# Scores two quads ahead, queries seven heads ahead, and a new order of work on ScalarE and VectorE

## The edit

The scores are made two quads ahead of the loop (`SOON`) where it was one, the queries seven where it was six, and the swap of query halves takes its buffer by the job's own number. In ScalarE's quad the exponentials stand before the output highs. In VectorE's quad the pieces of the recurrence stand before the output lows and the additions. The absorption of a group's query weights moves one quad forward, with what reads it.

```diff
@@ -74,9 +74,10 @@
 WAVE_STARTS = (4, 18)
 MCOL = 128 + 2 * QR2 + KVLR + 2 * DR
 VCOL = KVLR + D
-LEAD = 6
-FIRST_BANKS = (4, 5, 6, 7, 4, 6)
-FIRST_FREE = (0, 0, 0, 0, 1, 3)
+LEAD = 7
+SOON = 2
+FIRST_BANKS = (4, 5, 6, 7, 4, 6, 5)
+FIRST_FREE = (0, 0, 0, 0, 1, 3, 2)
 Y_SLOTS = (2, 3)
 FCOL = 2 * KT * 128 + D
 STAGES = 2
@@ -536,9 +537,9 @@
             for n in range(NQ):
                 c, k = n // BQ, n % BQ
                 if n + LEAD < NQ:
-                    swap_halves(n + LEAD, n % 2)
+                    swap_halves(n + LEAD, (n + LEAD) % 2)
                 if c == 0:
-                    if k % BC == 2 and k // BC + 2 < NG:
+                    if k % BC == 1 and k // BC + 2 < NG:
                         grp = k // BC + 2
                         sp.wait_ge(mw_done, 2 * grp + 2)
                         if grp + 1 < NG:
@@ -717,12 +718,12 @@
                     scale_probs(n)
                 if n + LEAD - 1 < NQ:
                     take_sine(n + LEAD - 1)
-                ahead = n + 11
+                ahead = n + LEAD + 5
                 if ahead % BC == 0 and BQ <= ahead < NQ:
                     load_mw(ahead // BQ, ahead % BQ // BC)
                 if c and k % BC == 0 and n < NQ:
                     load_wo(c, k // BC)
-                if c == 0 and k % BC == 1 and k // BC + 2 < NG:
+                if c == 0 and k % BC == 0 and k // BC + 2 < NG:
                     for i in range(2 * (k // BC + 2), 2 * (k // BC + 3)):
                         rot_parts(i, i)
                 if c == NCH - 1 and k == 6:
@@ -903,7 +904,8 @@
             recurrence_constants()
             for job in range(HG, LEAD):
                 take_query(job)
-            negative_max(0)
+            for n in range(SOON):
+                negative_max(n)
 
 
             wave = Linked(dve, wave_chain)
@@ -1111,22 +1113,22 @@
                     invert_sums(n)
                 if n + LEAD < NQ:
                     take_query(n + LEAD)
-                if n + 1 < NQ:
-                    negative_max(n + 1)
+                if n + SOON < NQ:
+                    negative_max(n + SOON)
                 for w, part in wave_parts(DVE_MID_SLOTS, n):
+                    dve_part(w, part)
+                if c == 0 and k % BC == 3:
+                    wo_low(k // BC)
+                if c == 0 and k % BC == 0 and k // BC + 2 < NG:
+                    for i in range(2 * (k // BC + 2), 2 * (k // BC + 3)):
+                        mw_low(i, i, bank(ABSORB_BANK)[:, 4 * KVLR * (i % 2):])
+                for w, part in wave_parts(DVE_SLOTS, n):
                     dve_part(w, part)
                 if n > 1:
                     outputs_low(n - 2)
-                if c == 0 and k % BC == 3:
-                    wo_low(k // BC)
-                if c == 0 and k % BC == 1 and k // BC + 2 < NG:
-                    for i in range(2 * (k // BC + 2), 2 * (k // BC + 3)):
-                        mw_low(i, i, bank(ABSORB_BANK)[:, 4 * KVLR * (i % 2):])
                 for m in range(KT):
                     if k % BC == Y_SLOTS[m] and BC <= n < NQ:
                         add_outputs(n // BC - 1, m)
-                for w, part in wave_parts(DVE_SLOTS, n):
-                    dve_part(w, part)
 
             for m in range(KT):
                 add_outputs(NCH * NG - 1, m)
@@ -1332,17 +1334,17 @@
                     probs_out(n - 2)
                 if c == 0 and k % BC == 3:
                     wo_high(k // BC)
-                if c == 0 and k % BC == 1 and k // BC + 2 < NG:
+                if c == 0 and k % BC == 0 and k // BC + 2 < NG:
                     for i in range(2 * (k // BC + 2), 2 * (k // BC + 3)):
                         mw_high(i, bank(ABSORB_BANK)[:, 4 * KVLR * (i % 2):])
                 if c == NCH - 1 and k == 6:
                     high_piece(0)
                 for w, part in wave_parts(ACT_SLOTS, n):
                     act_part(w, part)
+                if n + 1 < NQ:
+                    exponentials(n + 1)
                 if n > 1:
                     outputs_high(n - 2)
-                if n + 1 < NQ:
-                    exponentials(n + 1)
 
             act.wait_ge(y_added, TOTAL)
 
@@ -1605,7 +1607,18 @@
             pe.wait_ge(cast_set, 1)
             for job in range(HG, LEAD):
                 queries(job)
-            scores(0)
+            for n in range(SOON):
+                scores(n)
+
+            def absorb_group(grp):
+                pe.wait_ge(raw_m_in, 16 * (grp + 1))
+                pe.wait_ge(mwl_set, 2 * grp)
+                now(pe, wol_set, grp - 2)
+                for i in range(2):
+                    absorb_queries(2 * grp + i, bank(ABSORB_BANK)[:, 4 * KVLR * i:])
+
+            pe.wait_ge(qt_set, HG + 1)
+            absorb_group(2)
 
 
             def variances(w, i):
@@ -1702,8 +1715,8 @@
                 c, k = n // BQ, n % BQ
                 if n + LEAD < NQ:
                     queries(n + LEAD)
-                if n + 1 < NQ:
-                    scores(n + 1)
+                if n + SOON < NQ:
+                    scores(n + SOON)
                 for w, part in wave_parts(PE_SLOTS, n):
                     pe_part(w, part)
                 if n == NQ + 1:
@@ -1720,13 +1733,8 @@
                     pe_part(w, part)
                 if c == 0 and k % BC == 2:
                     absorb_outputs(k // BC)
-                if c == 0 and k % BC == 0 and k // BC + 2 < NG:
-                    grp = k // BC + 2
-                    pe.wait_ge(raw_m_in, 16 * (grp + 1))
-                    pe.wait_ge(mwl_set, 2 * grp)
-                    now(pe, wol_set, grp - 2)
-                    for i in range(2):
-                        absorb_queries(2 * grp + i, bank(ABSORB_BANK)[:, 4 * KVLR * i:])
+                if c == 0 and k % BC == BC - 1 and k // BC + 3 < NG:
+                    absorb_group(k // BC + 3)
 
             for m in range(KT):
                 project_outputs(NCH * NG - 1, m)
```

## The computation

```python
q = rms_norm(hidden_states @ q_a_w, q_a_ln_w) @ q_b_w      # 32 heads, 128 + 64 wide
c_kv, k_rot = ckv[..., :KVLR], ckv[..., KVLR:]             # 64 + 64 wide
kv = rms_norm(c_kv, kv_a_ln_w) @ kv_b_w
scores = (einsum('bqhd,bkhd->bhqk', q_pass, k_pass) + einsum('bqhd,bkd->bhqk', q_rot, k_rot)) * scale
p = softmax(where(causal, scores, min), axis=-1)
out = einsum('bhqk,bkhd->bqhd', p, v).reshape(B, S, NH * DV) @ o_w
x = x + out
x = x + wkv(time_decay, time_first, layernorm(x), ctx)     # a scan over the 128 tokens
x = x + moe(layernorm(x))
```

## The kernel as it stood

| what | value |
|---|---|
| median of 3 runs | 1081.14 us (1081.01 to 1082.44) |
| profiled execution, its own time | 1082.88 us |
| its span in the profile | 1081.1 us |
| TensorE (PE) busy, share of the span | 950.8 us, 88% |
| TensorE weight loads (PEld, overlap PE) | 719.1 us, 67% |
| VectorE (DVE) | 687.3 us, 64% |
| GpSimd (POOL) | 562.8 us, 52% |
| ScalarE (ACT) | 498.0 us, 46% |

### Profiler output for the unedited kernel

The page is one execution under the profiler, slowest core; times in us unless marked ns, Lnnn a source line. Parts: engine busy times, 40 slices in busy tenths (PEclk is TensorE's granted clock), DMA queues, the critical chain, the costliest instruction groups (busy, mean ns, idle before and its releaser), DMA issues.

```text
span 1081.1 us, 17493 instructions
## 1 busy us (share of the span) xinstructions
PE 950.8 (88%) x5345; PEld 719.1 (67%) x5345; DVE 687.3 (64%) x1389; ACT 498.0 (46%) x1691; POOL 562.8 (52%) x533
## 2 busy tenths in 40 slices
PE   5999699999998979998988998997879699789976
PEld 3757567677766757676756765765666577578765
DVE  1255666666678787778787769778436766244431
ACT  1212255555554545554554554554544634244440
POOL 1111545555566667766685668576458554133330
PEclk8978899999998999998998999999989899899998
DMA  9996166465523523432442363342113122033327
GB/s 284 243 243 180 41 194 210 142 220 159 158 79 103 149 87 98 145 102 84 120 132 84 103 175 104 96 124 54 30 52 98 34 62 67 0 91 92 93 81 233
DMA packets 79354, 130.97 MB, mean 121 GB/s; under 512 B 10624, under 2 KB 47936, under 8 KB 79264
## 3 DMA queue, kind: packets, MB, share of 16 engines
q1 hardware_dynamic: 62800, 82.76, 28.1%
q0 software_dynamic: 16464, 47.10, 13.9%
HBM read 71.98 MB, written 41.06 MB: 105 GB/s over the span
## 4 chain that ended last, share of the span: by engine, by line
PE 51%; POOL 16%; DVE 13%; issue 12%; ACT 4%; DMA 3%; SPq 0%; DVEq 0%; POOLq 0%; ACTq 0%
PE ps L1410 47%; POOL qa L639 5%; POOL p L644 3%; PE ps L1528 2%; DVE qt L852 2%; DVE nmax L858 2%; ACT p L1259 2%; DMA qs<-qt 2%; PE ps L1801 1%; DVE qa L849 1%; DVE ps L1092 1%; POOL hs L689 1%; PE ps L1825 1%; DVE oTl L870 1%; POOL e2b L665 1%
## 5 line engine op out<-in xcount | busy, mean ns | idle before, releaser
L644 POOL TENSOR_TENSOR p<-p,pinv 128x512 f32<-128x512 f32 x128 | 133.0, 1039 | 205.2 <-DVE pinv L865 204.7
L1259 ACT ACTIVATE p<-ps,nmax 128x128 f32<-128x128 f32 x512 | 180.8, 367 | 115.2 <-DVE nmax L858 113.0
L639 POOL TENSOR_TENSOR qa<-qa,qs 128x512 f32<-128x512 f32 x128 | 163.2, 1275 | 48.6 <-DMA qs<-qt 48.4
L1410 PEld LDWEIGHTS ps<-ka,qa 128*128 128x128 f32 x1024 | 139.7, 198 | 3.7
L1410 PE MATMUL ps<-ka,qa 128*128 128x128 f32 x1024 | 138.5, 279 | 0.0
L1273 ACT ACTIVATE oTh<-ps 128x256 fp32r<-128x256 f32 x128 | 49.1, 384 | 187.1 <-PE ps L1410 187.1
L1410 PE MATMUL ps<-qn1h,mw 128*128 128x512 f32 x256 | 115.2, 450 | 11.4 <-DVE mw L772 6.9
L849 DVE TENSOR_TENSOR qa<-ps,rope 128x512 f32<-128x512 f32 x128 | 87.1, 681 | 50.8 <-PE ps L1410 50.3
L1410 PE MATMUL ps<-pT,ckv 128*64 128x256 f32 x512 | 85.6, 413 | 30.4 <-ACT pT L1266 30.2
L1259 ACT ACTIVATION_READ_ACCUMULATOR p<-ps,nmax 128x1 f32 x512 | 105.0, 205 | 0.0
L1410 PE MATMUL ps<-oTh,wo 128*128 128x512 f32 x256 | 99.2, 428 | 1.7 <-DVE oTl L870 0.9
(11 more groups left out here) (230 smaller groups left out, 1972.4 us busy)
## 6 DMA issues: line engine op xcount, KB each, us to landing
mw<-mws POOLq DMA_DIRECT2D x24, 1024.0 KB, 5.6
hs<-hrow SPq DMA_DIRECT2D x64, 258.0 KB, 8.7
qs<-qt SPq DMA_DIRECT2D x256, 64.0 KB
wo<-wos POOLq DMA_DIRECT2D x24, 512.0 KB, 4.1
mws<-mw SPq DMA_DIRECT2D x8, 1024.0 KB, 8.1
raw_m<-in_head SPq DMA_DIRECT2D x8, 896.0 KB, 6.2
raw_v<-in_head SPq DMA_DIRECT2D x8, 640.0 KB, 6.0
rows<-hs SPq DMA_DIRECT2D x39, 129.0 KB, 2.1
```

The source lines that it names most:

```text
L639: pool.tensor_tensor(query, query, qs[:, job % 2, :], ALU.subtract).then_inc(q_set, 1)
L644: pool.tensor_tensor(p[:, n % 3, :, :], p[:, n % 3, :, :], pinv[:, n % 3, :].unsqueeze(2).to_broadcast([128, HG, S]), ALU.mult).then_inc(s ...
L1259: last = act.activation(p[:, n % 3, hd, :], bank(S_BANK + n % 2)[:, hd * S:hd * S + S], ACT.Exp, bias=nmax[:, n % 2, hd:hd + 1], accum_out ...
L1410: return pe.matmul(out, lhsT, rhs, start=start, stop=stop, **kw)
```

## Measured

Run time went up by 1.0%.

The changed kernel takes 1092.0 us (median of 4 runs, 1089.4 to 1095.2) where the kernel before takes 1081.1 us beside it: a ratio of 1.010, with a 95% interval of 1.0072 to 1.0129. The change makes the kernel slower by 11 us. The profiled execution took 1089.44 us, its span is 1087.6 us.

The account below looks back on a forecast made before the run. It took TensorE as nearly full after absorption, with its largest wait over 300 to 790 us for ScalarE's copy of the transposed probabilities. 1081 - 18 (waits removed) + 5 (late values and projections) = 1068 us, range 1056 to 1080.

Parts of the forecast that it names:

- The seventh query keeps the distances: Query chain from projection to sine to scores: distances unchanged, so TensorE's 8.5 us wait for finished queries stays.
- Nothing could be won between 250 and 300 us: After absorption of the head weights: TensorE is busy 49.90 of 50 us, so nothing can be won there.
- some 60% was to go: TensorE's waits for ScalarE's copy of transposed probabilities, 300 to 790 us: of 30.2 us some 60% goes, 18 us.
- About 5 us were to be given back: VectorE's output lows and additions behind the recurrence pieces: about 5 us lost for late values and projections.
- The way named to the other side: Output lows behind long recurrence pieces stop the next weighing, say 1 us in 30 quads: 1093 us; slower overall 0.18.
- The start was to be about even: Kernel start, with one more query, score and absorbed group: about even.

## Looking back

### Why the prediction was wrong

Forecast were 1068 us and a gain; measured were 1092.0 us and a loss of 11 us. The main cause is a stall in the stretch where TensorE was full. The first scores of a group of four heads now follow the group's last query after two short quads, and in that gap GpSimd issues the 1 MB load of the absorbed weights, beside the swap of halves (two 64 KB transfers) that finishes this query. With the load issued one quad later and nothing else altered, the changed kernel took 1078.7 us, 13.3 us less; the waits for queries between 228 and 350 us fell from 10.3 us to 1.0 us, and quads 24 to 39, which had gone from 74.2 us to 86.2 us, took 76.5 us.

- The step that failed was this: "The seventh query keeps the distances from projection to sine to scores as they were, so the wait of 8.5 us stays". The distance was counted in quads. A group has two short quads and two long ones (with output projection); the scores of a new group, made a quad earlier, have only the two short ones between them and the last query. The load, which the step passed over, took the slack that was left: the sine part started 6.85 us after the turned query where it starts 2.83 us after it with the load a quad later, and TensorE stood up to 2.8 us ahead of the scores in each of four groups. It took both: in the kernel before the load is also issued close behind the group's last query, 0.99 us after it is turned where the changed kernel has 0.06 us, and the sine part starts 4.80 us after the turned query, but a long quad covers it; the changed kernel with the load a quad later has the short quads, but a quick swap, and TensorE hardly stands in either (no wait for queries there, and 1.0 us). The load's place alone is worth little: in the kernel before, with its load issued a quad later, quads 24 to 39 took 74.8 us. (Between 300 and 790 us the wait for queries did stay, 8.5 us before and 7.4 us after.)
- Nothing could be won between 250 and 300 us, where TensorE was busy 49.90 of 50 us: true, but a full stretch can lose, and it was left out of the sum for that reason: TensorE was busy 41.65 us there after the change. In quads 24 to 39 lies the loss of the profiled execution, 12.0 us; quads 40 to 123 won 5.8 us (445.1 us to 439.3 us).
- Of 30.2 us of waits for the transposed probabilities some 60% was to go, and 18 us of time with them. The waits went, and further than forecast: 2.0 us were left, and the exponentials' wait for the maximum fell from 82.2 us to 5.2 us. But the step from waits to time failed as well: TensorE then waited 25.0 us for output lows, where it had waited 0.9 us, and its idle time in quads 40 to 123 fell only from 47.7 us to 44.5 us. So the stall is not all that was missing: with the load issued a quad later in both, the changed kernel took 1078.7 us and the kernel before 1079.1 us.
- About 5 us were to be given back for output lows and additions behind the recurrence pieces. Mis-sized: TensorE waited 25.9 us for output lows over the whole span. That does not make the new order a mistake: with the load a quad later, the old order on VectorE took 1084.2 us and the new one 1078.7 us. The lows wait less in the old order (10.7 us against 29.0 us), but queries, exponentials and the recurrence's results wait more.
- The way named to the other side was late output lows that stop the weighing, 1093 us. The time was met, the cause was not: with 29.0 us of such waits and the load a quad later, the kernel took 1078.7 us. That the measured time lies close to it is luck.
- The start was to be about even, and nearly was: quad 23 ended 1.0 us later than before.

The parts of the change also depend on one another, which the prediction did not treat. The two new orders alone, in the kernel before, took 1102.8 us: the exponentials then waited 228.8 us for the maximum, with the output highs behind them. The leads alone took 1116.0 us. Both together took 1092.0 us, and with the load a quad later 1078.7 us, 0.3% under the kernel before (ratio 0.9971, 0.9944 to 0.9997). That remainder is no proof that the change with its load a quad later is better than its parent, which with the same edit took 1079.1 us.

Left open: why the leads under the old orders lose as much as they do in quads 40 to 123 (460.4 us against 445.1 us). Waits explain little of it: TensorE was idle 49.9 us there against 47.7 us, and the other 13 us it worked longer on the same instructions, at a mean granted clock of 0.93 against 0.97 of full (the clock goes between its two levels, 2.4 and 1.2 GHz). What lowered the clock no run shows. The load's share is known for one pair: with ScalarE's new and VectorE's old order, the load a quad later took the kernel from 1110.2 us to 1084.2 us.

### What to carry to other kernels

A lead counted in steps of a loop is worth only the time of the steps that it spans: when a lead or a consumer is moved by a step, add up the lengths of the steps that now lie between, and compare them with the latency of the chain (here the scores came 10.3 us after the start of the fourth matmul of a group's last query, 2.8 us of it standing, when the load ran beside the swap, and 7.4 us were enough with the load out of the way). A stage in which the bounding engine is full has nothing to give but can lose, so it belongs in the sum. A wait that is removed is not yet time won: compare the idle time of the bounding engine over the stage, and its granted clock, for another wait may take the place of the first. When an index formula ties a bulk load to a lead, check what small transfer on the critical chain is in flight at its new moment.

### What the runs showed of the hardware

A small transfer on the critical chain slowed much beside a large one although another engine had issued it. The 64 KB transfers of the swaps landed between 1.9 and 6.5 us after their issue in the changed kernel's stretch from 228 to 310 us (minimum, median and maximum of the tile's view). Of the two transfers of one group's last query, turned by 268.68 us, the first, issued at 268.71 us and 0.03 us ahead of the 1 MB load, landed after 2.1 us; the second, issued at 269.26 us and 0.52 us behind it, landed after 6.2 us (second line):

```profile
DMA to landing us min/median/max: 1.9/2.7/6.5
```

```profile
DMA to landing us min/median/max: 6.2/6.2/6.2
```

The Trainium skill, "DMA: Bandwidth & Descriptors", section "Issuing engines are not separate DMA queues", says that transfers started by the scalar, sync or gpsimd engine run on the same 16 DMA engines and interleave. The trace agrees: with GpSimd's 1 MB load in flight, SyncE's swap let the sine part start 6.85 us after the turned query, and without it 2.83 us after.
